# GAT layers of a four-layer graph network: spans that shrink towards the end of a layer, and up to two groups mixed in a step

## The chip, the cores and the metric

The kernel runs on one core of a Trainium2 chip. The metric is the time of one execution on the device in microseconds (us), here the median of three runs. The engines are named as in the profile: TensorE (PE; PEld is its loading of weights), VectorE (DVE), ScalarE (ACT), GpSimd (POOL) and SyncE (SP), which only issues transfers.

## The reference

Four graph layers run one after the other over 3125 nodes of 128 features and 53125 edges sorted by destination `dst`, each with a residual and a layer norm: a weighted neighbour sum, an attention layer with a feed-forward part, a block of two GAT layers, and a second attention layer. The change touches the block of two GAT layers. Cut to what matters:

```python
def _gatv2_layer(x, src, dst, Wl, Wr, att, bias):
    xs = (x @ Wl).reshape(n, HEADS, HID)          # 2 heads of 64
    xd = (x @ Wr).reshape(n, HEADS, HID)
    e = leaky_relu(xs[src] + xd[dst], NEG_SLOPE)
    logits = einsum('ehc,hc->eh', e, att)
    m = segment_max(logits, dst, n)
    alpha = exp(logits - m[dst])
    denom = segment_sum(alpha, dst, n)
    alpha = alpha / (denom[dst] + SOFTMAX_EPS)
    msg = alpha[:, :, None] * xs[src]
    return segment_sum(msg, dst, n).reshape(n, HEADS * HID) + bias
for i in range(2):
    x = relu(pairnorm(_gatv2_layer(x, src, dst, Wl[i], Wr[i], att[i], bias[i])))
```

## The kernel before

The edges, padded, stand in 416 tiles of 128. Four tiles are a group (`G = 4`), so there are 104 groups (`NG`). All synchronisation is written out by hand with semaphores; each engine runs its own program in fixed order.

**Before the first layer.** SP loads indices and, for each group, the `src` values along (`sources`) and four windows of x. The first four groups' loads are issued ahead of `load_rest` (line 407), which then issues on the same queue: the table of relative destinations, the edges' ends, six transfers into `near_dst` (L418), x (L420 and L422), and some thirty weights (L424); then come the sources (L453) and windows (L437) of group 4 and on. In this stage, `send`, TensorE spreads group g+1 before it merges group g, VectorE makes `place`, and GpSimd scatters four times a group with an adding indirect transfer (L561). After the last `place`, VectorE runs `masks` (L862 to L886), which compares each edge's destination with its neighbours' and writes the tables `same_*`, `apart_*`, `touch_*`, `far_*`, `copies`, `whole_*` and `stop_*` that the softmax needs; then it waits for the first product of the layer norm (L1129).

**A GAT layer (`gat`).** Its logits need a softmax over all edges of a node, and a node's edges lie side by side. So the groups are taken in spans of 13 (`SPAN = 13`, 8 spans). Each engine loops over steps; step s does three things:

- It *unites* group s+1: GpSimd has gathered its rows of `xs_table` (L584, four indirect gathers a group) into a ring of 25 slots, SP has loaded windows of `xd_table`, ScalarE has made the one-hot `hotT` (L665, L670), and TensorE adds both into `psZ` (L1346, L1350). VectorE then rates group s (`rate` L970), reduces it (`reduce` L976) and writes its logits (`logit` L982). GpSimd runs up to 8 groups ahead (`AHEAD`).
- If a span's last group was rated 1, 2, 3 or 4 steps ago, it does the piece of the *span's chain* with that lag (`span_at`): `by_row`, `scan_tops`, `top_ends`, `carry_tops` at lag 1; `tops_down`, `shift_by_tops`, `first_tops`, the exponent, `scan_sums` at lag 2; `sum_ends`, `carry_sums`, `sums_down`, `divide` at lag 3; `alphas_up`, `kept_part`, `keep_up` at lag 4. This turns a span's logits into its `alpha`. The pieces pass between TensorE and VectorE.
- It *mixes* group s-17 (`LAG = SPAN + 4`): ScalarE has made its one-hot `hot` (L613 squares, L620), VectorE multiplies (`weigh` L990), TensorE sums (`gathered` L1358), and in the next step VectorE adds the four results into the accumulator (`add`, L1007), each waiting for the one before. Where a span begins, `rescale` (L1074) first scales one column by what `keep_up` left in PSUM.

The last group is rated at step 103, the last is mixed at step 120. In what follows "the tail" is what comes after step 103. After the last add, `pairnorm` begins (L1186). The second layer runs the same `gat` again.

The order in which VectorE takes one step:

```python
for step in range(NG + LAG + 1):
    m = step - LAG
    add = adder(m - 1)
    rate(step)
    # chain pieces scan_tops, shift_by_tops, carry_sums, kept_part
    weigh(m)
    add(0); reduce(step); add(1); add(2); logit(step); add(3)
    # chain pieces carry_tops, scan_sums, divide
```

## Time and profile before

| | us |
|---|---|
| median of three runs | 3528.18 (3522.94 to 3533.16) |
| the profiled execution, its own time | 3523.55 |
| its span in the trace | 3521.6 |
| busy: PE, DVE, ACT, POOL | 2408.0, 1871.7, 1663.6, 2299.9 |

The span is what the trace covers; the own time has 2 us around it. Busy times count instructions alone, without the time in which an engine waits for a semaphore or issues a transfer. A share over the whole span is an average over stages; the rows further down are of single stretches.

### The profile page before, as it was taken

The numbers are of one execution on the slowest core, as the hardware profiler recorded it, in microseconds if no ns is written. First come the engines' busy times: TensorE is split into PE (matmuls) and PEld (weight loads), VectorE is DVE, ScalarE is ACT, GpSimd is POOL, SyncE is SP. The second block draws the span as 40 slices with busy tenths as digits, with TensorE's granted clock in tenths as the row PEclk, the third lists the DMA queues.
The fourth block names the chain that finished last, engine by engine and source line by source line (L and its number), as shares of the span: only waits on it lengthen the run. The fifth ranks groups of instructions, "written<-read, shape, count | busy, mean of one in ns | idle before, by whom it ended". The sixth has DMA issues, their size and how long they took to land.

```text
span 3521.6 us, 60019 instructions
## 1 busy us (share of the span) xinstructions
PE 2408.0 (68%) x13958; PEld 2077.8 (59%) x13958; DVE 1871.7 (53%) x5490; ACT 1663.6 (47%) x3850; POOL 2299.9 (65%) x2115
## 2 busy tenths in 40 slices
PE   3656666664777777785678777467777766777777
PEld 3555555554566666663567666356666645666666
DVE  2222222222467776543566667246766665777763
ACT  2332232231456665333465666346566555665652
POOL 4888888884477777304777773277777507777770
PEclk8565555556899999777887887778888778999996
DMA  8666666664455555205666662466666315555551
GB/s 223 108 106 106 103 104 107 104 91 92 141 155 157 154 158 154 71 0 136 163 154 150 160 157 64 109 161 155 154 155 156 94 38 164 156 158 154 158 150 31
DMA packets 555984, 449.88 MB, mean 128 GB/s; under 512 B 106504, under 2 KB 474678, under 8 KB 555318
## 3 DMA queue, kind: packets, MB, share of 16 engines
q0 software_dynamic: 126464, 191.83, 26.8%
q1 hardware_dynamic: 429366, 256.33, 26.7%
q8 instruction: 57, 0.93, 0.1%
q14 instruction: 97, 0.79, 0.1%
HBM read 395.04 MB, written 52.38 MB: 127 GB/s over the span
## 4 chain that ended last, share of the span: by engine, by line
POOL 23%; issue 11%; PE 8%; DVE 6%; DMA 5%; ACT 1%; DVEq 0%; SPq 0%; POOLq 0%; ACTq 0%
POOL nodebuf L584 13%; POOL rowbuf L548 6%; POOL rowbuf L584 4%; DMA nodebuf<-xs_table,src_idx 2%; PE psA L1346 2%; DMA rowbuf<-kv_table,idx 1%; PE psA L1350 1%; PE psQ L1358 1%; DVE nodebuf L1007 1%; DMA xd_table<-rowbuf 1%; PE psQ L1466 1%; DVE nodebuf L899 1%; DVE msg L990 1%; DVE msg L952 1%; PE psA L1428 0%
## 5 line engine op out<-in xcount | busy, mean ns | idle before, releaser
L548 POOL DMA_INDIRECT rowbuf<-kv_table,idx x832 | 805.5, 968 | 325.0 <-issue 235.6
L584 POOL DMA_INDIRECT nodebuf<-xs_table,src_idx x608 | 592.2, 974 | 376.4 <-DMA xd_table<-rowbuf 191.7
L561 POOL DMA_INDIRECT agg_table<-rowbuf,place x416 | 658.2, 1582 | 170.0 <-issue 120.7
L1268 PE MATMUL psQ<-winbuf,hotT 128*128 128x128 f32 x2496 | 422.2, 321 | 298.6 <-ACT hotT L629 245.9
L1268 PEld LDWEIGHTS psQ<-winbuf,hotT 128*128 128x128 f32 x2496 | 363.8, 224 | 380.6 <-issue 324.0
L629 ACT COPY hotT<-psT 128x512 f32<-128x512 f32 x312 | 182.5, 585 | 832.3 <-PE psT L1258 819.3
L613 ACT ACTIVATE hot<-iota,dst_rel 128x128 f32<-128x128 f32 x1664 | 525.5, 387 | 12.7 <-PE psQ L1358 12.5
L1286 PE MATMUL psA<-hot,msg 128*128 128x128 f32 x1664 | 356.5, 298 | 114.2 <-DVE msg L952 109.8
L899 DVE TENSOR_TENSOR nodebuf<-nodebuf,psA 128x256 f32 x832 | 349.0, 419 | 53.9 <-issue 3.8
L1346 PE MATMUL psA<-nodebuf,ident 128*128 128x260 f32 x608 | 213.6, 485 | 222.9 <-DMA nodebuf<-xs_table,src_idx 220.8
L1286 PEld LDWEIGHTS psA<-hot,msg 128*128 128x128 f32 x1664 | 265.0, 200 | 152.8 <-DVE nodebuf L899 104.1
L1298 PE MATMUL psA<-msg,score 128*128 128x128 f32 x832 | 206.0, 426 | 198.2 <-issue 136.3
L1288 PE MATMUL psA<-hot,score 128*128 128x128 f32 x1664 | 337.3, 286 | 0.0
L970 DVE SCALAR_TENSOR_TENSOR leaky<-psA,att 128x512 f32<-128x512 f32 x208 | 143.5, 690 | 313.9 <-PE psA L1350 303.2
L1298 PEld LDWEIGHTS psA<-msg,score 128*128 128x128 f32 x832 | 179.0, 317 | 221.6 <-issue 221.5
L620 ACT ACTIVATE hot<-hot,ones 128x512 f32<-128x512 f32 x416 | 297.6, 715 | 7.9
L1350 PEld LDWEIGHTS psA<-winbuf,hotT 128*128 128x128 f32 x1664 | 284.0, 240 | 21.7
L920 DVE TENSOR_TENSOR place<-off,src_f 128x4 int32<-128x4 f32 x104 | 17.2, 165 | 515.2 <-DMA agg_table<-rowbuf,place 514.2
L1358 PE MATMUL psQ<-hot,msg 128*128 128x128 f32 x1664 | 271.8, 316 | 20.1 <-DVE msg L990 11.4
L930 DVE TENSOR_TENSOR prod<-rowbuf,psQ 128x512 f32<-128x512 f32 x208 | 143.0, 688 | 258.5 <-DMA rowbuf<-kv_table,idx 256.9
L1346 PEld LDWEIGHTS psA<-nodebuf,ident 128*128 128x128 f32 x608 | 128.7, 235 | 257.1 <-issue 167.4
L1350 PE MATMUL psA<-winbuf,hotT 128*128 128x130 f32 x1664 | 280.2, 324 | 0.0
(227 smaller groups left out, 4218.0 us busy)
## 6 DMA issues: line engine op xcount, KB each, us to landing
winbuf<-xd_table SPq DMA_DIRECT2D x832, 65.0 KB
winbuf<-q_table SPq DMA_DIRECT2D x832, 64.0 KB
nodebuf<-in_src SPq DMA_DIRECT2D x104, 256.0 KB, 3.7
winbuf<-in_x SPq DMA_DIRECT2D x416, 64.0 KB
prod<-rel_table SPq DMA_DIRECT2D x104, 256.0 KB
score<-rel_table SPq DMA_DIRECT2D x104, 256.0 KB
rowbuf<-kv_table,idx POOLq DMA_INDIRECT x832
nodebuf<-xs_table,src_idx POOLq DMA_INDIRECT x608
```

Of the source, the lines that this page charges most:

```text
L548: pool.indirect_dma_start(out=rows[s][:, k * width:(k + 1) * width], out_offset=None, in_=table, in_offset=bass.IndirectOffsetOnAxis(ap=id ...
L561: pool.indirect_dma_start(out=agg_table[k], out_offset=bass.IndirectOffsetOnAxis(ap=place[s][:, k:k + 1], axis=0), in_=rows[s][:, k * D:(k ...
L584: pool.indirect_dma_start(out=slot[:, k, :], out_offset=None, in_=xs_table[n][:, :], in_offset=bass.IndirectOffsetOnAxis(ap=src_idx[:, G * ...
L613: last = nc.scalar.activation(hot[s][:, k, :], iota[:, :], ACT.Square, bias=rel(i, s, k), scale=-1.0)
L899: V.tensor_tensor(d, d, psS[s % 2][:, k], ALU.add).then_inc(ns.acc_written.sem, 1)
L1268: last = mm(psQ[par][:, k * D:(k + 1) * D], hotT[par][:, k, :], window[s][:, k, :], start=True, stop=True)
L1286: last = mm(psS[par][:, k, 0, :], messages(s, k), hot[s][:, k, :], start=True, stop=True)
L1288: last = mm(psS[par][:, k, 1, :], weights(par, k), hot[s][:, k, :], start=True, stop=True)
L1298: last = mm(psA[par][:, k * D:(k + 1) * D], matched[par][:, k, :], msg[par][:, k, :], start=True, stop=True)
L1346: mm(psZ[par][:, k:k + 2, 0:GW], ident[:, :], ring[g % RING][:, k:k + 2, :], start=True, stop=False)
L1350: last = mm(psZ[par][:, k, 0:GW], hotT[par][:, k, :], wide_window[s][:, k, :], start=False, stop=k % 2 == 1)
L1358: last = mm(psQ[m % 2][:, k * P:(k + 1) * P], msg[m % 2][:, k, :], hot[m % SLOTS][:, k, :], start=True, stop=True)
```

## The change

The spans of a layer become 13 groups six times, then 10, 6, 5 and 5: ten spans in place of eight. A list `MIXED_AT`, made when the program is built, says which groups each step mixes: a group may be mixed once its span's last group was rated 5 steps ago (`CHAIN`), one per step before step 88 (`CATCH_UP`) and up to two from there on. So groups 0 to 70 are mixed in the same steps as before (17 to 87). Then:

```
step   88    89    90    91    92    93    94    95    96    97    98    99
mixes  71,72 73,74 75,76 77    78,79 80,81 82,83 84,85 86,87 -     88,89 90,91
step   100   101   102   103   104   105   106   107   108    109     110
mixes  92,93 -     -     94,95 96,97 98    -     -     99,100 101,102 103
```

Step 110 is the last that mixes, in place of 120. The adds of all groups mixed in a step follow in the next step, spread over the four places of `add`. The work buffers of the chain are cut to the rows of the span, two rows of a span for each of its tiles. `rescale` moves from the end of a step to just ahead of the first add of a span and reads a copy in SBUF (`copy_kept`) that is made at lag 4, after `keep_up`. `near_dst` is loaded with one transfer for the six even spans and one for each of the other four, for each of 3 shifts and 2 heads; `masks` works on the six even spans at once and on the other four one by one, and compares the edges' ends span by span.

```diff
-SPAN = 13
-NSPAN = NG // SPAN
-ST = SPAN * G
+SPANS = [13] * 6 + [10, 6, 5, 5]
+EVEN = SPANS.count(SPANS[0])
+NSPAN = len(SPANS)
...
-LAG = SPAN + 4
+CHAIN = 5
+CATCH_UP = 88
...
+MIXED_AT = []
+while sum(len(groups) for groups in MIXED_AT) < NG:
+    done, step = sum(len(groups) for groups in MIXED_AT), len(MIXED_AT)
+    MIXED_AT.append([m for m in range(done, min(done + (2 if step >= CATCH_UP else 1), NG))
+                     if SPAN_START[SPAN_OF[m]] + SPANS[SPAN_OF[m]] - 1 + CHAIN <= step])
...
-                        sp.dma_start(near_dst[h * ST:(h + 1) * ST, n],
-                                     a["dst"][at:at + EPAD].rearrange("(c j p) -> j c p", c=NSPAN, j=ST)).then_inc(s_edges, 16)
+                        sp.dma_start(near_dst[h * ST:(h + 1) * ST, n, 0:EVEN],
+                                     a["dst"][at:at + EVEN * ST * P].rearrange("(c j p) -> j c p", c=EVEN, j=ST)).then_inc(s_edges, 16)
+                        for c in range(EVEN, NSPAN):
+                            first, tiles = at + SPAN_START[c] * G * P, SPAN_TILES[c]
+                            sp.dma_start(near_dst[h * tiles:(h + 1) * tiles, n, c],
+                                         a["dst"][first:first + tiles * P].rearrange("(j p) -> j p", p=P)).then_inc(s_edges, 16)
...
+                for some, rows_ in [(slice(0, EVEN), SR)] + [(slice(c, c + 1), span_rows(c)) for c in range(EVEN, NSPAN)]:
...
+                    for c in range(NSPAN):
+                        first, tiles = SPAN_START[c] * G, SPAN_TILES[c]
+                        for h in range(GHEADS):
...
                         if k == 0:
                             dve.wait_ge(ns.sums_ready.sem, ns.sums_ready.base + m + 1)
-                            if m % SPAN == 0 and m:
-                                dve.wait_ge(sm.rescaled.sem, sm.rescaled.base + m // SPAN)
+                            if m and m == SPAN_START[SPAN_OF[m]]:
+                                rescale(SPAN_OF[m])
+                                dve.wait_ge(sm.rescaled.sem, sm.rescaled.base + SPAN_OF[m])
...
+                def copy_kept(c):
+                    if c > 0:
+                        dve.wait_ge(sm.keep_up.sem, sm.keep_up.base + c)
+                        link(V.tensor_copy(kept_col[c % 2][:, :], psT[1][:, 384:385]))
...
-                for step in range(NG + LAG + 1):
-                    m = step - LAG
-                    add = adder(m - 1)
+                for step in range(STEPS + 1):
+                    adding = [add for m in mixed_at(step - 1) for add in adds(m)]
+
+                    def add(k):
+                        for one in adding[k * len(adding) // G:(k + 1) * len(adding) // G]:
+                            one()
...
-                    if 0 <= m < NG:
+                    for m in mixed_at(step):
                         weigh(m)
```

On SP's queue, in `load_rest` before, from the table of relative destinations to the first weight:

```order
L410 DMA rel_table<-rowspace 104x4x128
L412 DMA endbuf<-in_dst 1x416x1 x4
L418 DMA rowspace<-in_dst 52x8x128 x6
L420 DMA xN<-in_x 128x24x128
L422 DMA xN<-in_x 53x128
L424 DMA W<-in_L_gnn_W 128x128
```

In the changed kernel, at the same place, the last two of six such sets and what follows them:

```order
L442 DMA rowspace<-in_dst 40x128
L442 DMA rowspace<-in_dst 24x128
L442 DMA rowspace<-in_dst 20x128 x2
L438 DMA rowspace<-in_dst 52x6x128
L442 DMA rowspace<-in_dst 40x128
L442 DMA rowspace<-in_dst 24x128
L442 DMA rowspace<-in_dst 20x128 x2
L444 DMA xN<-in_x 128x24x128
L446 DMA xN<-in_x 53x128
L448 DMA W<-in_L_gnn_W 128x128
```

So 24 transfers of 40, 24 and 20 rows stand ahead of x, with the same rows of `dst` in all.

VectorE, a step without a chain piece before (`leaky` is rate's output, `msg` weigh's, `nodebuf` the accumulator; the ISA rows are address arithmetic):

```order
L970 SCALAR_TENSOR_TENSOR leaky<-psA,att 128x512
L990 TENSOR_TENSOR msg<-nodebuf,alpha 128x512
L1007 ISA
L1007 TENSOR_TENSOR nodebuf<-nodebuf,psQ 128x128
L976 TENSOR_REDUCE raw<-leaky 128x4x2
L1007 ISA
L1007 TENSOR_TENSOR nodebuf<-nodebuf,psQ 128x128
L1007 ISA
L1007 TENSOR_TENSOR nodebuf<-nodebuf,psQ 128x128
L982 TENSOR_TENSOR logits<-raw,psA 128x4x2
L1007 ISA
L1007 TENSOR_TENSOR nodebuf<-nodebuf,psQ 128x128
```

The changed kernel, step 93 of a layer, from the `reduce` on; two `weigh` and two adds stand ahead of it, two more adds behind it:

```order
L1015 TENSOR_REDUCE raw<-leaky 128x4x2
L1047 ISA
L1047 TENSOR_TENSOR nodebuf<-nodebuf,psQ 128x128
L1047 ISA
L1047 TENSOR_TENSOR nodebuf<-nodebuf,psQ 128x128
L1047 ISA
L1047 TENSOR_TENSOR nodebuf<-nodebuf,psQ 128x128
L1047 ISA
L1047 TENSOR_TENSOR nodebuf<-nodebuf,psQ 128x128
L1022 TENSOR_TENSOR logits<-raw,psA 128x4x2
L1047 ISA
L1047 TENSOR_TENSOR nodebuf<-nodebuf,psQ 128x128
```

Two adds stand now at each place where there was one.

VectorE in the tail before, group 91's adds between the `weigh` of 92 and of 93:

```order
L296 TENSOR_LOAD first_dst
L990 TENSOR_TENSOR msg<-nodebuf,alpha 128x512
L1007 ISA
L1007 TENSOR_TENSOR nodebuf<-nodebuf,psQ 128x128
L1007 ISA
L1007 TENSOR_TENSOR nodebuf<-nodebuf,psQ 128x128
L1007 ISA
L1007 TENSOR_TENSOR nodebuf<-nodebuf,psQ 128x128
L1007 ISA
L1007 TENSOR_TENSOR nodebuf<-nodebuf,psQ 128x128
L296 TENSOR_LOAD first_dst
L990 TENSOR_TENSOR msg<-rowbuf,alpha 128x512
```

The changed kernel, behind the last chain: groups 99 and 100 are weighed, then 101 and 102, and only then the adds of 99 begin, with the rescaling first:

```order
L1114 TENSOR_TENSOR keep<-open_sum,psT 1x2
L1119 COPY kept_col<-psT 128x1
L1031 TENSOR_TENSOR msg<-rowbuf,alpha 128x512
L1031 TENSOR_TENSOR msg<-nodebuf,alpha 128x512
L316 TENSOR_LOAD first_dst x2
L1031 TENSOR_TENSOR msg<-nodebuf,alpha 128x512 x2
L323 TENSOR_LOAD first_i
L1126 ISA
L1126 TENSOR_SCALAR nodebuf<-nodebuf,kept_col 128x1
L1047 ISA
```

Four `weigh` stand ahead of group 99's adds.

## Rows read from the trace of the kernel before

**Rows 1.** The page, part 4: the chain that ended last, shares by engine
```profile
POOL 23%; issue 11%; PE 8%; DVE 6%; DMA 5%; ACT 1%; DVEq 0%; SPq 0%; POOLq 0%; ACTq 0%
```

**Rows 2.** Stretches, both layers: us; busy of PE, PEld, DVE, ACT, POOL; clock, DMA
```profile
2082.75:2162.25 79.50, 56.64 (x355) 50.29 (x353) 54.40 (x154) 51.92 (x121) 54.65 (x57) 0.89 0.50 127
2162.25:2214.05 51.80, 34.53 (x174) 29.39 (x173) 38.24 (x115) 27.87 (x73) 0.00 (x0) 0.67 0.00 1
2718.53:2799.78 81.25, 60.03 (x358) 53.03 (x356) 54.68 (x154) 51.71 (x121) 55.49 (x55) 0.84 0.49 122
2799.78:2851.47 51.69, 33.73 (x174) 28.72 (x173) 38.36 (x117) 27.87 (x73) 0.00 (x0) 0.66 0.00 1
```

**Rows 3.** Waits, 2082.75 to 2162.25: who waited for whom, us, times, longest
```profile
DVE leaky L970 <- PE psA L1350: 16.8, 11, 3.9
```

**Rows 4.** Timeline, VectorE: start, us, instruction; one step of the first layer
```profile
2127.85 0.69 DVE L970 SCALAR_TENSOR_TENSOR leaky<-psA,att 128x512 f32<-128x512 f32 x1 [0.45 <-PE psA L1350]
2128.46 0.68 DVE L990 TENSOR_TENSOR msg<-nodebuf,alpha 128x512 f32<-128x512 f32 x1
2129.05 0.28 DVE L1007 TENSOR_TENSOR nodebuf<-nodebuf,psQ 128x128 f32 x1
...
2129.85 0.70 DVE L1007 TENSOR_TENSOR nodebuf<-nodebuf,psQ 128x128 f32 x2
...
2131.09 0.69 DVE L970 SCALAR_TENSOR_TENSOR leaky<-psA,att 128x512 f32<-128x512 f32 x1
```

**Rows 5.** Timeline, VectorE: a span's chain, groups 91 to 95
```profile
2098.00 0.69 DVE L970 SCALAR_TENSOR_TENSOR leaky<-psA,att 128x512 f32<-128x512 f32 x1
2098.99 0.42 DVE L1012 TENSOR_TENSOR_SCAN rowspace<-apart_fwd,psT 104x128 f32<-104x128 bf16 x1 [0.30 <-PE psT L1363]
...
2104.46 0.36 DVE L1021 TENSOR_TENSOR_SCAN top_back<-stop_bwd,psT 1x104 f32<-1x104 bf16 x1 [2.32 <-PE psT L1371]
...
2121.95 0.69 DVE L970 SCALAR_TENSOR_TENSOR leaky<-psA,att 128x512 f32<-128x512 f32 x1 [0.86 <-PE psA L1350]
```

**Rows 6.** Timeline, VectorE: two `weigh` in the tail
```profile
2188.65 0.69 DVE L990 TENSOR_TENSOR msg<-rowbuf,alpha 128x512 f32<-128x512 f32 x1
...
2190.93 0.69 DVE L990 TENSOR_TENSOR msg<-rowbuf,alpha 128x512 f32<-128x512 f32 x1
```

**Rows 7.** Timeline, ScalarE: the squares of one group
```profile
2128.54 1.26 ACT L613 ACTIVATE hot<-iota,dst_rel 128x128 f32<-128x128 f32 x4
```

**Rows 8.** Timeline, TensorE: half a `unite`, and two mixed groups
```profile
2119.97 1.94 PE L1350 MATMUL psA<-winbuf,hotT 128*128 128x130 f32 x8
...
2139.08 1.05 PE L1358 MATMUL psQ<-hot,msg 128*128 128x128 f32 x8
...
2184.80 2.05 PE L1358 MATMUL psQ<-hot,msg 128*128 128x128 f32 x8 [0.79 <-ACT hot L620]
```

**Rows 9.** Timeline, SP's queue: transfers of `load_rest`, then a window
```profile
32.17 4.63 SPq L418 DMA_DIRECT2D rowspace<-in_dst  x6
...
38.25 5.96 SPq L422 DMA_DIRECT2D xN<-in_x  x1
...
46.55 0.43 SPq L424 DMA_DIRECT2D Wkvq<-in_L_gnn_Wq  x1
...
60.18 1.89 SPq L437 DMA_DIRECT2D winbuf<-in_x  x4
```

**Rows 10.** Timeline, GpSimd: its first scatter after the pause
```profile
72.61 1.55 POOL L561 DMA_INDIRECT agg_table<-rowbuf,place  x1 [11.43 <-DVE place L920]
```

**Rows 11.** Timeline, VectorE in `masks` and behind, then GpSimd
```profile
804.57 1.22 DVE L867 TENSOR_TENSOR touch_fwd<-rowspace 104x1024 bf16<-104x1024 int32 x1
...
817.20 0.27 DVE L886 TENSOR_SCALAR last_stop<-last_whole 1x8 f32<-1x8 f32 x1
...
855.41 0.69 DVE L1129 TENSOR_TENSOR xN<-psA,xN 128x512 f32<-128x512 f32 x1 [34.07 <-PE psA L1428]
804.79 2.42 POOL L561 DMA_INDIRECT agg_table<-rowbuf,place  x1 [0.30 <-issue]
```

More of the change, by code:

```diff
@@ L105, in gnn_program @@
         keep = sb("keep", [1, GHEADS])
+        kept_col = [sb(f"kept_col{i}", [P, 1]) for i in range(2)]
         halves = sb("halves", [1, GHEADS, D])
@@ L886, in masks @@
+                for c in range(NSPAN):
+                    end = SPAN_START[c] * G + SPAN_TILES[c] - 1
+                    last = V.tensor_tensor(last_whole[:, c:c + 1], ends_i[:, 2, end:end + 1], ends_i[:, 0, end:end + 1], ALU.is_equal)
+                link(last)
                 link(V.tensor_scalar(last_stop[:, :], last_whole[:, :], BIG, -BIG, ALU.mult, ALU.add))
@@ L1414, in gat @@
                 unite(0)
-                for step in range(NG + LAG):
+                for step in range(STEPS):
                     for lag, piece in ((1, by_row), (2, tops_down), (3, sum_ends), (4, alphas_up)):
```

206 lines of the change are left out of this document (115 added, 91 removed).

## The prediction

> **What bounds the kernel now.** I read the page (which stages carry the chain), then stretches of the two GAT layers, then the VectorE's instructions and waits in them, and last SP's transfers at the start. A "step" is one pass of the loops in `gat`: `unite` of one group, mixing of an earlier one. On the VectorE it starts with `rate`, and I number it by that group.
>
> The chain is mostly GpSimd's [rows 1]: its gathers set the pace. The reader should see what happens at the end of a layer. While the last groups arrive (steps 88 to 103: 79.5 us in the first layer, 81.25 in the second) the VectorE works only 54.4 of 79.5 us [rows 2], and 16.8 us of the rest are waits for `unite` before `rate` [rows 3]. After group 103 GpSimd is silent, and 51.80 and 51.69 us follow [rows 2]: the part that the change wants to shorten.
>
> What a step costs where nothing is awaited: 3.24 us from `rate` to `rate`, with `weigh` 0.60, and adds that depend on each other 0.42 apart (two are 0.70) [rows 4]. A span's chain: its four steps took 2121.95 - 2098.00 = 23.95 us; less 4 x 3.24 and the waits of 2.32 and 0.86, which belong to gathers, the chain costs 7.8 us of VectorE [rows 4, 5]. In the tail a mixed group costs 2.28 us of VectorE, from one `weigh` to the next [rows 6].
>
> **The change, term by term.**
>
> *Moved groups.* By the diff's rule, step 88 begins at group 71 in both kernels. Through step 103 the old one mixes up to 86 (16 groups), the new one up to 95 (25 groups: 12 steps with two, one with one, and 97, 101 and 102 with none). Of 17 groups left behind the last `unite` 8 remain: 9 x 2.28 = 20.5 us leave the tail. That is the gain as it reads.
>
> *What steps 88 to 103 now cost the VectorE.* 16 x 3.24 = 51.8. Nine more `weigh`: 5.4. Eight more sets of four adds at 4 x 0.42 = 1.68 (the second group's have no `reduce` or `logit` to fill their gaps): 13.4. Three steps without adds, whose `reduce` and `logit` fill nothing: 0.66 each, 2. Spans now end at groups 87, 93 and 98 in this stretch: three chains of 7.8 and the new `copy_kept` (0.3 by the smallest instructions' length), 24; before there was one, hidden under the gathers. TensorE works in order and has two products ahead of each chain piece; I put `by_row` 1 us late twice and `tops_down` and `sum_ends` a little, 3 in all. Sum 100. The gathers still ask for 79.5 only, so the VectorE becomes the bound and group 103 is through 20.5 us later (18.75 in the second layer). ScalarE, busy 51.92 of 79.5 [rows 2], gets nine times four squares (1.26 [rows 7]) and a relu that I put no higher: at most 23 more, 75 of 100, so it hides.
>
> *The tail.* Weigh 8 x 0.60 = 4.8. Adds of groups 94 to 103, 10 x 1.6 = 16. The last chain 7.5 (carries over 40 columns in place of 104). Its waits for TensorE: steps 106 and 107 have little or nothing to mix meanwhile; I take 4 for `tops_down` behind two products, `sum_ends`, `alphas_up` and `keep_up`, which now must end before group 99. Groups 99 to 103 come as two, two, one: `weigh` of 102 waits for the product of 100 and stands ahead of the adds of 99. A product takes 2.05 us at the lower clock level, which the tail shows in part (granted clock 0.67), and 1.05 at the upper [rows 2, 8]: 2 x 2.05 less one weigh is 3.5, and 1 more ahead of the last adds. Rescaling and last wait: 1.3. Sum 38 against 51.8: -13.6.
>
> A layer: +20.5 - 13.6 = +7, and +18.75 - 13.6 = +5. Bounds: with no TensorE wait at all 97 and 29, so -5 and -7; with each double step held 0.75 us by its products and every wait at the lower clock, 109 and 41, so +19 and +17. I stay between, nearer the first, since chain and adds are rows and only the waits are judged.
>
> The Trainium skill ("VectorE: DVE Perf Modes", its section on the TRN2 errata) gives an SBUF operation 58 cycles plus one per column, with no term for partitions: smaller spans don't make the 128-column operations cheaper. On partitions the trace agrees: a scan of 104x128 took 0.42 us and one of 1x104 0.36 [rows 5]. By that page's figure a chain (15 operations of 128 columns at 0.19 us, four short ones) is an estimated 3.7 us, and each layer would come 8 us lower than my sum, at -1 and -3. The rows are twice that; I keep them.
>
> *The loads at the start.* `load_rest` issues 30 transfers of `dst` in place of 6, on SP's queue, ahead of x, the weights, and the sources and windows of group 4. Six took 4.63 us, the small load of x 5.96 (the queue was full), a weight 0.43, and the first window of group 4 started only at 60.18 [rows 9]. GpSimd then waited 11.43 us, until 72.61 [rows 10], for group 3, which TensorE merges behind group 4's window. After that GpSimd issues without a pause to the end of this stage, so a delay here passes on whole. Twenty-four more at 0.43 are 10.3 us; the bytes are the same, so part of the 5.96 drains meanwhile: I take +8. Bounds: 10.3 less 5.96 and a quarter of 4.63, +3; 24 at 4.63 / 6, +18.
>
> *Masks.* 22 instructions become 115. They ran from 804.57 to 817.47, 12.9 us, and the VectorE later waited 34.07 us [rows 11]. The long ones (1024 columns, 1.22) become one of 768 and four of 128 at about 0.28 (as an add of 128 columns [rows 4]), the edge compares 40 small ones that I put at 0.15: 25 us in all, 12 more, hidden by the 34.07; without that cover they would cost the 12. Beside them one of GpSimd's scatters took 2.42 us [rows 11], in a stage that GpSimd sets. If they are stretched as long again, +2.5; if the small ones stretch nothing, 0: I take +1.
>
> The Trainium skill ("SBUF — State Buffer", the "DVE blocks DMA" trap) says that some VectorE operations lock GpSimd out of a shared port pair, so that it can't write descriptors. The stretched row agrees.
>
> The first six spans, the lookahead and the ring stay as they are, in steps where the gathers ask for more than 3.24 us and a chain; `copy_kept`'s wait is made up there.
>
> **Sum.** 8 + 1 + 7 + 5 = +21 on the profiled execution's own 3523.55: 3544.6. That execution stands 4.6 below the median of the runs (3528.18); between the two bases I say 3547.
>
> **Rivals.**
>
> *It gains (0.13).* The VectorE keeps the gathers' pace in steps 88 to 103. For it: 25.1 us of that stretch it isn't busy. Then group 103 doesn't slip, both tails lose 13.6, and with 9 at the start the time is 3505. It decides where a chain in this stretch costs 1 us in place of 8. Against it: the nine groups alone, 5.4 + 13.4, fill the waits for `unite` [rows 3] before the two added chains come.
>
> *Level (0.22).* SP's transfers go under in the full queue (+3) and TensorE is ready nearly each time, half-way to the lower bound: layers +1 and -1. About 3527. For it: 5.96 us of queue wait, and a TensorE busy 56.64 of 79.5 [rows 2]. Against it: TensorE's fixed order, with two products ahead of each piece.
>
> *TensorE is the bound (0.10).* A double step holds a `unite` and two products; at the lower clock a product is 2.05 and the second half of a `unite` 1.94 [rows 8], near 8 in all, against 5.5 of the VectorE. Layers +19 and +17: 3569. For it: the clock was 0.89 and 0.84 in this stretch, so some of it ran low. Against it: it was higher here, with TensorE busier, than in the tail (0.67) [rows 2].
>
> *The forecast (0.55)*: 3530 to 3562.
>
> **How the numbers follow.** A measurement of this kernel tells about 0.3%, 10.6 us, from no change. Faster: the first rival and an edge of the second, 0.15. Same: the rest of the second and the low edge of the forecast, 0.25. Slower: 0.60. The range leaves out most of the first rival and the top of the third: 3516 to 3570.
>
> **What would show it.** Group 4's first window on SP near 68 in place of 60.18, GpSimd's row of 72.61 near 80. `rate` of 103 some 100 us after `rate` of 88, with hardly a wait for `unite` between, and GpSimd pausing there. The last add 38 us behind step 103, groups 99 to 103 in about 15 of them. Masks near 25 us, the wait behind them near 22. If steps 88 to 103 take 80, the first rival holds and my price of chains or adds is wrong; if double steps wait for products each time, the third holds.

## The result, and the profile after

The changed kernel takes 3560.37 us (median of five runs, 3548.44 to 3564.72) where the kernel before takes 3524.45 in the same comparison: a ratio of 1.0093, with a 95% interval of 1.0071 to 1.0116. It is slower, as forecast, but by 36 us between the medians (33 by the ratio) and not by 19 to 21. The profiled execution took 3560.37 too.

I read the traces at the same instructions of the VectorE. The last column is what each stretch, from the instruction above to this one, grew, in us:

| instruction | before | after | change of the stretch |
|---|---|---|---|
| masks begin | 804.57 | 810.31 | +5.7 |
| `rate` of group 88, first layer | 2082.75 | 2100.78 | +12.3 |
| `rate` of group 103 | 2159.13 | 2203.02 | +25.9 |
| `pairnorm` | 2214.05 | 2245.47 | -12.5 |
| `rate` of group 88, second layer | 2719.04 | 2743.74 | -6.7 |
| `rate` of group 103 | 2796.66 | 2848.37 | +27.0 |
| `pairnorm` | 2851.47 | 2890.51 | -12.7 |
| last instruction | 3518.09 | 3555.06 | -2.1 |

The start gives 5.7, the two layers 13.4 and 14.3, and the three other stretches 3.5 together. They hold mostly unchanged work (and the masks and steps 0 to 87, with the new copy of `kept_col`), and they scatter: from the first mask to `rate` of 88 passed 1290.5 us here, and 1297.8 and 1286.6 in two later runs (e5, e6) whose code is the same up to there. The kernel before took 1278.2, and 1284.8 in e8, so whether a few of the 12.3 belong to the change stays open. So each stretch below is compared from an instruction inside the layer, and times of whole kernels only by their ratio.

The page of the changed kernel, part 4, shares of the chain that ended last ([rows 1] before):

```profile
POOL 23%; issue 11%; DVE 7%; PE 7%; DMA 4%; ACT 1%; DVEq 1%; SPq 0%; POOLq 0%; ACTq 0%
```

The VectorE's share grew by a point. Where, the stretches tell: after, from `rate` of 88 to `rate` of 103 and from there to `pairnorm`, both layers (columns as in [rows 2]; there the first stretch ends with step 103, 3 us later than its `rate`):

```profile
2100.78:2203.02 102.24, 74.85 (x483) 64.60 (x481) 80.26 (x245) 66.32 (x164) 57.67 (x56) 0.86 0.41 100
2203.02:2245.47 42.45, 22.02 (x118) 19.42 (x118) 26.15 (x82) 11.83 (x33) 0.00 (x0) 0.58 0.00 1
2743.74:2848.37 104.63, 76.90 (x486) 66.64 (x484) 80.57 (x245) 65.45 (x163) 58.18 (x57) 0.84 0.39 97
2848.37:2890.51 42.14, 21.92 (x118) 19.32 (x118) 26.14 (x81) 11.82 (x33) 0.00 (x0) 0.58 0.00 1
```

The same two stretches of the kernel before:

```profile
2082.75:2159.13 76.38, 54.37 (x340) 48.52 (x339) 51.47 (x146) 49.93 (x116) 54.65 (x57) 0.89 0.53 132
2159.13:2214.05 54.92, 36.80 (x190) 31.15 (x188) 41.17 (x123) 29.87 (x78) 0.00 (x0) 0.69 0.00 1
```

The VectorE (the third busy time) is busy 28.8 us longer in a stretch that grew by 25.9. Of its 24.9 us of idle time 22.0 are still there, so nearly all that was added lies on its path. What it now waits for there, VectorE's waits after, first layer (us, times, longest; [rows 3] before):

```profile
DVE leaky L1009 <- issue: 4.4, 8, 0.6
DVE kept_col L1119 <- PE psT L1471: 4.0, 2, 3.7
DVE nodebuf L1047 <- DVE nodebuf L1047: 2.2, 11, 0.2
DVE rowspace L1070 <- PE psT L1441: 1.6, 2, 0.8
```

No wait is put down to `unite` any more, where there were 16.8 us. In its place stand pauses without a releaser before `rate`, and the new `copy_kept` waiting for TensorE. A step with two groups and the next `rate`, timeline of the VectorE after ([rows 4] is the single step, 3.24):

```profile
2134.10 0.69 DVE L1009 SCALAR_TENSOR_TENSOR leaky<-psA,att 128x512 f32<-128x512 f32 x1 [0.51 <-issue]
2134.71 1.28 DVE L1031 TENSOR_TENSOR msg<-nodebuf,alpha 128x512 f32<-128x512 f32 x2
...
2140.44 0.69 DVE L1009 SCALAR_TENSOR_TENSOR leaky<-psA,att 128x512 f32<-128x512 f32 x1 [0.52 <-issue]
...
2202.82 0.16 DVE L1119 COPY kept_col<-psT 128x1 f32<-128x1 f32 x1 [3.71 <-PE psT L1471]
```

The step takes 6.34 us (with one `rescale` in it), and the last row is what delays `rate` of 103 itself. That wait hides one for `unite`. TensorE after, around it (L1465 is `alphas_up`, L1404 ends the `unite` of 103, L1471 is `keep_up`):

```profile
2197.64 0.19 PE L1464 MATMUL psT<-ident,rowspace 40*1 40x2 f32 x2 [4.57 <-DVE rowspace L1109]
...
2199.91 1.94 PE L1404 MATMUL psA<-winbuf,hotT 128*128 128x130 f32 x8
2201.78 1.01 PE L1471 MATMUL psT<-keep,halves 1*128 1x1 f32 x4
```

TensorE stood 4.57 us for `divide`, and only then made `unite`, which ends at 2201.85; the copy adds about 1 us to it. The tail ([rows 5, 6] before), VectorE after:

```profile
2208.10 0.41 DVE L1054 TENSOR_TENSOR_SCAN rowspace<-apart_fwd,psT 40x128 f32<-40x128 bf16 x1 [2.40 <-PE psT L1418]
...
2216.15 0.35 DVE L1070 SCALAR_TENSOR_TENSOR rowspace<-far_fwd,psT,rowspace 40x128 f32<-40x128 bf16 x1 [2.08 <-PE psT L1441]
...
2232.94 0.69 DVE L1031 TENSOR_TENSOR msg<-nodebuf,alpha 128x512 f32<-128x512 f32 x1 [1.58 <-PE psQ L1412]
2234.64 0.69 DVE L1031 TENSOR_TENSOR msg<-nodebuf,alpha 128x512 f32<-128x512 f32 x1 [1.01 <-PE psQ L1412]
```

Chain pieces wait behind two products each, and `weigh` of 101 and 102 wait for the products of 99 and 100. From `rate` of 103 to the first `weigh` of the last span pass 27.0 us, and 15.4 from there to `pairnorm`, 3.08 for each of five groups.

GpSimd's last gather of the first layer, timeline after:

```profile
2174.26 0.95 POOL L608 DMA_INDIRECT nodebuf<-xs_table,src_idx  x1 [0.30 <-issue]
```

and before:

```profile
2153.51 0.95 POOL L584 DMA_INDIRECT nodebuf<-xs_table,src_idx  x1 [0.30 <-issue]
```

Before, `rate` of 103 follows the end of that gather by 4.7 us; after, by 27.8. The gathers of a layer took 530 to 535 us in both and GpSimd nowhere paused for the ring: what is late is the VectorE's backlog, not the gathers.

The start, SP's queue and then GpSimd's row after ([rows 9, 10] before):

```profile
31.67 0.34 SPq L438 DMA_DIRECT2D rowspace<-in_dst  x1
32.06 3.68 SPq L442 DMA_DIRECT2D rowspace<-in_dst  x4
...
47.06 3.66 SPq L446 DMA_DIRECT2D xN<-in_x  x1
...
66.58 1.89 SPq L461 DMA_DIRECT2D winbuf<-in_x  x4
```

```profile
77.39 1.55 POOL L585 DMA_INDIRECT agg_table<-rowbuf,place  x1 [18.25 <-issue]
```

The window is 6.4 later (66.58 for 60.18), GpSimd 4.8, and the masks 5.7. Masks after, their first row and the layer norm's first row behind them ([rows 11] before):

```profile
810.31 0.95 DVE L894 TENSOR_TENSOR touch_fwd<-rowspace 104x768 bf16<-104x768 int32 x1
...
860.96 0.69 DVE L1182 TENSOR_TENSOR xN<-psA,xN 128x512 f32<-128x512 f32 x1 [24.02 <-PE psA L1488]
```

### The profile page after: what moved, and what is told of

The parts are those of the page before. It is cut to its first block, busy times and chain, and to the rows that moved or that the text cites. A ratio compares the mean times of both kernels' runs of the same rounds, so it can differ in the third digit from the quotient of the medians.

```text
span 3558.6 us, 60584 instructions
## 1 busy us (share of the span) xinstructions
PE 2408.5 (68%) x14110; PEld 2073.9 (58%) x14110; DVE 1907.7 (54%) x5705; ACT 1664.2 (47%) x3862; POOL 2304.6 (65%) x2115
## 4 chain that ended last, share of the span: by engine, by line
POOL 23%; issue 11%; DVE 7%; PE 7%; DMA 4%; ACT 1%; DVEq 1%; SPq 0%; POOLq 0%; ACTq 0%
POOL nodebuf L608 13%; POOL rowbuf L572 6%; POOL rowbuf L608 3%; DVE nodebuf L1047 2%; PE psQ L1412 1%; DMA rowbuf<-kv_table,idx 1%; DMA nodebuf<-xs_table,src_idx 1%; DVE msg L1031 1%; DMA xd_table<-rowbuf 1%; PE psA L1400 1%; PE psA L1404 1%; DMA rowbuf<-xs_table,src_idx 1%; PE psQ L1526 1%; DVE nodebuf L928 1%; PE psA L1488 0%
## 5 line engine op out<-in xcount | busy, mean ns | idle before, releaser
L637 ACT ACTIVATE hot<-iota,dst_rel 128x128 f32<-128x128 f32 x1664 | 523.6, 386 | 24.9 <-PE psQ L1412 24.9
L1400 PE MATMUL psA<-nodebuf,ident 128*128 128x260 f32 x608 | 222.3, 501 | 203.0 <-DMA nodebuf<-xs_table,src_idx 197.4
L1404 PEld LDWEIGHTS psA<-winbuf,hotT 128*128 128x128 f32 x1664 | 284.7, 241 | 22.6
L1412 PEld LDWEIGHTS psQ<-hot,msg 128*128 128x128 f32 x1664 | 239.7, 222 | 71.6 <-issue 59.5
L1404 PE MATMUL psA<-winbuf,hotT 128*128 128x130 f32 x1664 | 279.7, 323 | 0.0
```

Source lines behind the costliest of these rows:

```text
L637: last = nc.scalar.activation(hot[s][:, k, :], iota[:, :], ACT.Square, bias=rel(i, s, k), scale=-1.0)
L1404: last = mm(psZ[par][:, k, 0:GW], hotT[par][:, k, :], wide_window[s][:, k, :], start=False, stop=k % 2 == 1)
L1412: last = mm(psQ[m % 2][:, k * P:(k + 1) * P], msg[m % 2][:, k, :], hot[m % SLOTS][:, k, :], start=True, stop=True)
```

## The experiments

Each was timed in five rounds (e3, e7, e8 and e9 in ten) beside the kernel before. In the table "stretch" is `rate` 88 to `rate` 103 and "tail" `rate` 103 to `pairnorm`, first and second layer.

| kernel | us | ratio to before (95%) | stretch | tail |
|---|---|---|---|---|
| before | 3524 to 3534 | | 76.4, 77.6 | 54.9, 54.8 |
| changed | 3560.37 | 1.0093 (1.0071, 1.0116) | 102.2, 104.6 | 42.5, 42.1 |
| e1 even spans, two per step | 3545.01 | 1.0045 (1.0027, 1.0063) | 87.7, 87.0 | 56.2, 56.0 |
| e2 `near_dst` late | 3547.25 | 1.0047 (1.0029, 1.0065) | 104.8, 103.0 | 42.4, 42.1 |
| e3 one chain more, one per step | 3535.76 | 1.0019 (1.0007, 1.0032) | 77.5, 76.5 | 54.8, 54.0 |
| e4 one chain less | 3556.07 | 1.0074 (1.0061, 1.0087) | 91.4, 92.2 | 50.4, 49.6 |
| e5 single tail | 3553.89 | 1.0067 (1.0052, 1.0082) | 102.4, 105.0 | 38.3, 37.1 |
| e6 interleaved | 3554.33 | 1.0069 (1.0056, 1.0082) | 99.3, 100.7 | 41.1, 40.8 |
| e7 four doubles | 3535.87 | 1.0015 (1.0004, 1.0025) | 79.4, 79.4 | 56.8, 56.7 |
| e8 before, `near_dst` late | 3521.45 | 0.9974 (0.9963, 0.9985) | 79.2, 74.6* | 55.0, 54.8 |
| e9 doubles earlier | 3529.69 | 0.9997 (0.9985, 1.0008) | 83.7, 85.5 | 48.6, 48.8 |
| e10 spans of 8 | 3508.30 | 0.9929 (0.9911, 0.9947) | 78.6, 78.3 | 43.0, 42.3 |
| e11 spans of 8, `near_dst` late | 3498.54 | 0.9904 (0.9889, 0.9919) | 76.1, 79.3 | 42.4, 42.4 |
| e12 loads apart | 3552.48 | 1.0054 (1.0039, 1.0068) | 96.8, 97.4 | 40.1, 39.9 |

*e8's layers are those of before; its two stretches, 2.8 longer and 3.0 shorter, show how far one trace can be trusted for a single layer.

**e1, the steps of two without the added chains.**

```diff
-SPANS = [13] * 6 + [10, 6, 5, 5]
+SPANS = [13] * 8
```

> The changed kernel with eight even spans of 13 again; groups are still mixed by the list, one per step before step 88 and up to two from there. Mixed through step 103: 91 groups (nine steps with two), so 13 are left and not 22. Loads at the start and masks are as before the change. My theory (from step 88 on the VectorE is the bound, and an added chain costs it 8 us): steps 88 to 103 take 51.8 for sixteen steps, 5.4 and 13.4 for nine more groups, 7.8 for one chain, 1 for TensorE, and 4.5 for nine stalls of 0.5 between the two weigh of a step, 84 in all against 79.5 and 81.25 before; the tail 7.8 + 4 for the chain and its waits, 13 groups at 2.28 and 2 more, 43.5 against 51.8. About -4 and -5.5 a layer, so about 3515 where the kernel before has 3524.5. Rival 1, two groups in a step cost time by themselves (TensorE, or stalls), whatever the spans: 95 or more for steps 88 to 103 and a time of 3535 or more. Rival 2, the moved groups lie wholly under the gathers: steps 88 to 103 stay at 79.5, the time is 3506.

(The text miscounts: the kernel before leaves 17 groups for the tail, so four are moved and not nine, by nine steps of two, and five steps up to 103 mix nothing.) Windows of e1, first layer:

```profile
2093.38:2181.10 87.72, 63.98 (x384) 56.90 (x383) 62.50 (x177) 52.81 (x123) 56.16 (x57) 0.84 0.48 118
2181.10:2237.31 56.21, 29.44 (x142) 25.38 (x142) 32.83 (x96) 24.99 (x68) 0.00 (x0) 0.58 0.00 0
```

My theory gave 3515, it is 3545. Against before each layer costs 12.6 and 10.5 us, nearly as much as in the changed kernel, with no added chain: rival 1 is nearer. (By the ratio e1 is 16 us slower, less than the 23 of the two layers in its one trace, whose execution lay 7 above the median.) Timeline of e1, the VectorE in two steps of two, and VectorE and TensorE in the tail:

```profile
2155.42 0.69 DVE L1009 SCALAR_TENSOR_TENSOR leaky<-psA,att 128x512 f32<-128x512 f32 x1 [0.50 <-issue]
...
2161.39 0.69 DVE L1009 SCALAR_TENSOR_TENSOR leaky<-psA,att 128x512 f32<-128x512 f32 x1 [0.50 <-issue]
...
2197.26 1.29 DVE L1031 TENSOR_TENSOR msg<-nodebuf,alpha 128x512 f32<-128x512 f32 x2
...
2204.49 3.79 PE L1412 MATMUL psQ<-hot,msg 128*128 128x128 f32 x16 [2.69 <-DVE nodebuf L1047]
...
2206.59 0.69 DVE L1031 TENSOR_TENSOR msg<-rowbuf,alpha 128x512 f32<-128x512 f32 x1 [0.50 <-PE psQ L1412]
2208.32 0.69 DVE L1031 TENSOR_TENSOR msg<-rowbuf,alpha 128x512 f32<-128x512 f32 x1 [1.03 <-PE psQ L1412]
```

Three things are to be seen. A step of two costs 5.97 us, while a gathered group arrives every 5.0 (16 in 79.5, [rows 2]): the VectorE no longer makes up for a chain's 8 us. In the tail the chain stands alone and takes 2197.26 - 2181.10 = 16.2 us, with no group mixed beside it, where before 22.0 pass with five. Behind it thirteen groups take 40.05, 3.08 each, against 2.28 from `weigh` to `weigh` in [rows 6] and 32.9 for the same thirteen before, from 2181.17 on: both `weigh` stand ahead of the adds that free the PSUM for TensorE's next product, so TensorE waits 2.69 for the VectorE and then the VectorE for TensorE.

**e2, the 30 transfers into `near_dst` behind the first stage's fetches.**

```diff
             turns(sp, fetch_sources, load_rest)
+            load_near_dst()
```

(`load_near_dst` holds the loop over `near_dst` that stood in `load_rest`.)

> The changed kernel with only this moved: the 30 transfers into near_dst are issued behind the loop that fetches the groups' sources and windows, in place of ahead of x and the weights. My theory (these transfers delay the first window of group 4, on which GpSimd waits): the window starts at about 52 in place of 66.6, GpSimd's wait of 18.25 shrinks to 4 or less, and the time falls by 11 or more against the changed kernel (the 6.4 that the change added, and what six transfers had cost before), to about 3548. The masks have 24 us of cover left behind them, so they may start late without a price. Rival, the start is bound by something else behind that window (x, the weights, the merging by TensorE): less than 3 us, 3557 or more. Other rival: the masks now start late by more than the 24 us, since the transfers end only after the last fetch, and the time grows.

Timeline of GpSimd in e2, its first longer wait:

```profile
64.71 1.55 POOL L589 DMA_INDIRECT agg_table<-rowbuf,place  x1 [6.31 <-DVE place L953]
```

The first window of group 4 starts at 53.16, GpSimd's row stands at 64.71 and not 77.39, and the masks start 13.6 us earlier (796.76). By the ratios the gain is 0.46%, 16 us, against 11 expected. The wait behind the masks, 24.14, still hides all.

**e3, one added chain, never two groups in a step.**

```diff
-SPANS = [13] * 6 + [10, 6, 5, 5]
+SPANS = [13] * 6 + [9, 9, 8]
-CATCH_UP = 88
+CATCH_UP = 1000
```

> The changed kernel with spans of 13 six times, then 9, 9 and 8, and never more than one group mixed in a step: nine chains in place of eight, groups mixed in the same steps as before the change, 24 transfers into near_dst in place of 6. My theory: an added chain costs nothing where one group is mixed in a step, since steps 88 to 103 leave the VectorE 25 us; the layers stay within 1 us each of those before, and only the start costs 4 to 5. About 3529 where the kernel before has 3524.5. Rival, an added chain costs its 8 us wherever it stands (it holds up rate, and so the ring of gathered rows): 16 more, 3545.

Windows of e3, first layer:

```profile
2096.60:2174.05 77.45, 60.53 (x365) 53.56 (x364) 56.67 (x169) 46.46 (x111) 55.23 (x57) 0.82 0.54 129
2174.05:2228.85 54.80, 36.12 (x186) 30.74 (x185) 41.27 (x126) 32.05 (x84) 0.00 (x0) 0.65 0.00 1
```

From `rate` of 88 to `pairnorm` the layers are 0.9 longer and 1.9 shorter than before: most of two chains stand in the first layer's stretch (169 instructions for 146) and it does not grow by more than traces scatter. A chain's price is hidden as long as steps mix one group. In time, 0.19% for the 4 to 5 us expected. The start costs a little less than expected: masks at 807.45, +2.9.

**e4, the changed kernel with one chain less.**

```diff
-SPANS = [13] * 6 + [10, 6, 5, 5]
+SPANS = [13] * 6 + [9, 9, 8]
```

> As the changed kernel, but with spans of 13 six times, then 9, 9 and 8: two groups per step from step 88 on, one chain fewer in steps 88 to 103, one group more left for the tail (nine and not eight), the last span of 8 and not 5. My theory (each chain costs 8 us where the VectorE is the bound): steps 88 to 103 take 94 to 97 in place of 102.2 and 104.6, the tail 44 in place of 42.4, the start 1.5 less. About 14 less than the changed kernel, 3546. Rival, the two groups per step cost the time and the chains are hidden in it: steps 88 to 103 stay above 100, and the time is 3558 or more.

Windows of e4, first layer:

```profile
2094.38:2185.78 91.40, 66.55 (x416) 58.22 (x416) 69.21 (x201) 59.87 (x147) 54.14 (x54) 0.87 0.43 108
2185.78:2236.13 50.35, 26.14 (x133) 23.12 (x132) 30.22 (x94) 16.46 (x46) 0.00 (x0) 0.56 0.00 1
```

The stretch is 10.8 and 12.4 us shorter, but with one chain and one mixed group less. A second group costs a step 2.73 (5.97 less 3.24), which leaves 8.1 and 9.7 for the chain: among steps of two it costs its 8 or a little more. But the tail takes 50 and not 44: eight groups in steps of two behind the last chain, and the chain held up by the last double step's adds and products. The time is 3556 in place of 3546, and its interval overlaps that of the changed kernel; neither text was right in its sum.

**e5, no step of two after step 103.**

```diff
-    MIXED_AT.append([m for m in range(done, min(done + (2 if step >= CATCH_UP else 1), NG))
+    MIXED_AT.append([m for m in range(done, min(done + (2 if CATCH_UP <= step < NG else 1), NG))
```

> The changed kernel, but with two groups mixed in a step only in steps 88 to 103; from step 104 on one per step. What the runs so far showed: in the tail of the even spans with two per step, thirteen groups took 40.05 us, 3.08 each, where the kernel before needs 2.28. Theory A (in a step of two, both weigh stand ahead of the adds of the two earlier groups, TensorE's next product needs the PSUM that those adds free, and so the two engines wait for each other): eight groups are left behind step 103, five of them behind the last chain, and one per step gives them back 0.8 each: tail 36 to 39 in place of 42.4 and 42.1, steps 88 to 103 as they are (102 to 105), time 6 to 12 less than the changed kernel's. Theory B (the price of two lies in the register loads alone, 0.5 us per step of two): 2 us less per layer at most. Theory C (chain and product latency set the tail, not the order): no change, or longer by the added steps.

The tail falls by 4.2 and 5.0, to 38.3 and 37.1, and the stretch stays: the size that theory A gave, so steps of two in the tail cost that much, which theory B (2 us) does not reach. Where it falls is another matter. VectorE in e5, the first row of `tops_down`'s piece and the first `weigh` of the last span:

```profile
2223.64 0.35 DVE L1070 SCALAR_TENSOR_TENSOR rowspace<-far_fwd,psT,rowspace 40x128 f32<-40x128 bf16 x1 [0.51 <-PE psT L1441]
...
2236.60 0.69 DVE L1031 TENSOR_TENSOR msg<-rowbuf,alpha 128x512 f32<-128x512 f32 x1 [0.17 <-DVE kept_col L1119]
```

Up to that `weigh` pass 24.2 and 22.3 us in place of 27.0 and 26.7, behind it 14.1 and 14.8 in place of 15.4 and 15.5. So 2.8 and 4.4 come from the chain, whose pieces no longer stand behind two groups (0.51 of wait for 2.08), and only 1.4 and 0.6 from the groups behind it, where theory A had put five of its eight 0.8. The granted clock, 0.54 and 0.63 for 0.58 twice, does not explain it: the first layer is shorter at a lower one. In time it is 0.26%, 9 us; the two intervals overlap, so it is the tails that show it.

**e6, the second `weigh` behind the first group's adds.**

```diff
-                    for m in mixed_at(step):
+                    for m in mixed_at(step)[:1]:
                         weigh(m)
                     add(0)
                     if step < NG:
                         reduce(step)
                     add(1)
+                    for m in mixed_at(step)[1:]:
+                        weigh(m)
                     add(2)
```

> The changed kernel, but in a step that mixes two groups the VectorE's second weigh stands behind the four adds of the first earlier group, not ahead of them; groups, spans and steps are as changed. Theory A (both weigh ahead of the adds make VectorE and TensorE wait for each other): the tail falls from 42.4 to 36 to 39, and steps 88 to 103, where such waits are short, from 102.2 and 104.6 by 0 to 3; time 8 to 16 less than the changed kernel's. Theory B (register loads): no change at all, since the loads stay. Theory C (TensorE's order sets the tail): no change.

The tail falls by 1.4 and 1.3 only, the stretch by 2.9 and 3.9. In the tail all of it lies behind the chain (14.0 twice in place of 15.4 and 15.5; ahead of it 27.1 and 26.8). So the order of `weigh` and adds, theory A's mutual wait, is worth 1.4 of the 4.2 to 5.0 that e5 gave; the rest is the chain behind two groups, which e6 leaves as it was. In time the two intervals overlap again.

**e7 and e9, even spans, two per step only in steps 100 to 103, or 96 to 103.**

```diff
-SPANS = [13] * 6 + [10, 6, 5, 5]
+SPANS = [13] * 8
-CATCH_UP = 88
+CATCH_UP = 100
-    MIXED_AT.append([m for m in range(done, min(done + (2 if step >= CATCH_UP else 1), NG))
+    MIXED_AT.append([m for m in range(done, min(done + (2 if CATCH_UP <= step < NG else 1), NG))
```

(e9 has `CATCH_UP = 96`.)

> Eight even spans, and two groups mixed only in steps 100 to 103; everywhere else one per step; loads and masks as before the change. Four groups are moved out of the tail (thirteen are left where the kernel before has seventeen), with no added chain. Theory (a moved group costs 2.7 us where it goes, 2.28 us where it came from, and gains only what it fills of the VectorE's pause under the gathers): the VectorE is 8 us behind the gathers after the chain of group 90, recovers 1.8 in each single step up to 99, and then loses 1 in each of four double steps: rate of 103 comes 3 to 5 later than before, the tail is 54.9 less 4 x 2.28, 45.8. Each layer gains 4 to 6, the time is 3514 to 3521 beside 3529.8 for the kernel before. Rival: moved groups never gain, each layer stays within 1 us of before.

> As the run with four moved groups (even spans, at most two per step, one per step in the tail), but two groups per step from step 96 on and not from step 100: the same four groups are moved, with six double steps (96 to 101), and steps 102 and 103 mix nothing. What the last run showed: from rate of 103 to the first weigh of the last span the kernel before takes 22.0 us with four groups mixed beside the chain, and the run with four moved groups 24.1, since the eight adds and two products of its last double steps stand in front of the chain; with nothing left in front of it the even spans with two per step everywhere took 16.2. Theory (a group mixed beside the tail's chain lies half in the waits of that chain, so moving it away gives 1.5 and not 2.28, and only where it is done before the chain begins): rate of 103 comes 1 to 4 later than before, then 16.2 and 32.8: 49 for the tail in place of 54.9. A gain of 2 to 5 per layer, time 3520 to 3526 beside 3530. Rival: no gain, because what the tail loses the last steps ahead of it take: within 1 us of before per layer.

Windows of e7, first layer:

```profile
2102.74:2182.15 79.41, 58.17 (x364) 51.65 (x364) 56.02 (x158) 53.35 (x126) 55.18 (x55) 0.89 0.53 128
2182.15:2238.99 56.84, 30.87 (x165) 26.29 (x164) 37.82 (x114) 25.83 (x68) 0.00 (x0) 0.69 0.00 1
```

and of e9:

```profile
2084.59:2168.26 83.67, 60.19 (x386) 53.31 (x384) 61.52 (x176) 53.06 (x126) 55.94 (x57) 0.92 0.51 123
2168.26:2216.89 48.63, 27.02 (x142) 22.82 (x142) 32.64 (x96) 25.74 (x68) 0.00 (x0) 0.68 0.00 1
```

e7's stretch grew by 3.0 and 1.8, where 3 to 5 was said, but its tail did not shrink, it grew by 1.9: I had counted four groups out of it at 2.28. From `rate` of 103 to the first `weigh` of the last span passed 22.04 us before, with five groups weighed in it (step 103's own and four more), and 24.13 in e7 with two, both in step 103, and the adds of the step before. e9 moves the same four earlier and its tail is the 49 expected, but its stretch is 7.3 and 7.9 longer and not 1 to 4: I had forgotten the 8 us that the VectorE is behind after the chain of group 90, which six steps of 5.97 can't make up (`rate` waits for `unite` once behind that chain in the second layer, and not at all in the first). e9 comes out level with before (0.9997), and e7 0.15% slower: four moved groups give nothing, the rival of both texts.

**e8, the kernel before with `near_dst` late** (the edit of e2).

> The kernel before the change, with its six transfers into near_dst issued behind the loop of the first stage's fetches. In the changed kernel moving its 30 brought the first window of group 4 from 66.6 to 53.2 and the masks 13.6 us forward. Theory (the time of these issues on SP's queue, no more): the window starts at 53 in place of 60.2, GpSimd's row at 65 in place of 72.6, the time falls by 7 to 8 to about 3522. Rival, the six transfers lie in a queue that is full of x anyway: the small load of x takes 4.2 to 6 either way and the gain is 4 or less.

The window starts at 54.16, GpSimd's row stands at 66.06, the masks begin 7.0 earlier (797.57): a gain of 0.26%, 9 us, as the theory said.

**e10, spans of 8 in one-group steps, and e11, the same with `near_dst` late.**

```diff
-SPANS = [13] * 6 + [10, 6, 5, 5]
+SPANS = [8] * 13
-CATCH_UP = 88
-RING = 25
+CATCH_UP = 1000
+RING = 20
...
-                for buf, room in ((nodebuf[:, NPAD:], 18), (rowbuf, 7)) for j in range(room)]
+                for buf, room in ((nodebuf[:, NPAD:], 18), (rowbuf, 2)) for j in range(room)]
...
-        leaky = [sb(f"leaky{i}", [P, G, D]) for i in range(2)]
+        fold = to_spare[:, 0:D]
+        leaky = [rowbuf[:, (6 + i) * G * D:(7 + i) * G * D].rearrange("p (k f) -> p k f", k=G) for i in range(2)]
...
```

(What is left out puts `fold` where `leaky[0]` served as a work buffer once, ahead of the layers.)

> Thirteen even spans of 8, one group per step everywhere, mixed 12 steps after its rating and not 17; the ring of gathered rows has 20 slots in place of 25 (12 + 8 groups ahead, as 17 + 8 before), and the buffer of rate's output and one small product are laid into memory that is free there. So the last span has eight groups and the tail twelve in place of seventeen, without any step of two; there are thirteen chains in place of eight, all in steps where the gathers ask for 5.0 us and the VectorE needs 3.24 and 8 us of chain per 8 steps, 4.24. Theory (the pause under the gathers pays for a chain, and the tail for every group behind the last chain): the gathers set the pace of all 104 steps, rate of 103 is at most 2 later than before, the tail 22.0 and eight groups at 2.28 and 3.2, 43.4, in place of 54.9. Each layer gains 9 to 11; time 3507 to 3512 beside 3530. Rival 1: more chains cost 8 us each in the VectorE or hold up TensorE: five more chains a layer, up to 40 slower a layer. Rival 2: a shorter ring makes GpSimd wait.

> The even spans of 8 as in the run with them, and the six transfers into near_dst issued behind the first stage's loop of fetches. Theory: both gains add, since one lies in the first 75 us and the other in the tails: 7 to 9 below the run with spans of 8, about 3500 beside 3530. Rival: the masks, now over thirteen spans, become late: their wait behind them, 34 us before, must stay above 0, else the gain shrinks.

Windows of e10, both layers:

```profile
2097.26:2175.86 78.60, 56.96 (x378) 49.86 (x377) 57.91 (x174) 50.51 (x119) 54.83 (x57) 0.90 0.55 132
2175.86:2218.88 43.02, 30.80 (x150) 26.29 (x149) 32.31 (x99) 20.07 (x53) 0.00 (x0) 0.58 0.00 1
2718.63:2796.94 78.31, 57.04 (x384) 49.94 (x382) 58.21 (x174) 49.40 (x117) 55.80 (x57) 0.91 0.53 130
2796.94:2839.20 42.26, 26.47 (x143) 22.28 (x142) 32.06 (x100) 20.96 (x56) 0.00 (x0) 0.68 0.00 1
```

A tail as short as the changed kernel's, at 43 and 42, behind a stretch as short as that of before plus 2.2 and 0.7: the layers gain 9.7 and 11.9, the kernel 0.71% by the ratio, 21.5 us between the medians (3529.82 for the kernel before). Neither rival holds: five more chains a layer cost nothing that a trace shows, and GpSimd's gathers nowhere wait longer than 0.3 us for the shorter ring. e11 takes 3498.54, another 9.8 by the medians (7 to 9 were said); its masks began only 3.4 earlier than e10's, so of those 9.8 a part is scatter, and the two intervals overlap a little. The wait behind its masks is 28.43, so they are not late. It is the fastest version: 0.96% under the kernel before by the ratio, 31 us by the medians.

**e12, e6 with the second group's registers loaded just before its first add.** The edit, against e6:

```diff
-                def adds(m):
-                    firsts = load_firsts(DVE, m)
+                def adds(m, early):
+                    firsts = load_firsts(DVE, m) if early else []
                     def add(k):
                         if k == 0:
+                            if not early:
+                                firsts.extend(load_firsts(DVE, m))
...
-                    adding = [add for m in mixed_at(step - 1) for add in adds(m)]
+                    adding = [add for i, m in enumerate(mixed_at(step - 1)) for add in adds(m, i == 0)]
```

> The run with interleaved weigh and adds (3554.3; steps 88 to 103 in 99.3 and 100.7 us), and in it the second group's four destinations are loaded into registers just before its first add, not together with the first group's at the step's start; single steps are untouched. The profile showed 0.50 us of idle time without a releaser before rate in most steps that had begun with two loads, six to nine such per layer in steps 88 to 103. Theory A (the two loads in a row are what rate waits behind, and one can run ahead beside the other work): those pauses go and nothing comes in their place, 3 to 5 us less per layer, 3546 to 3549. Theory B (each load costs the VectorE's queue its time wherever it stands): the pause moves from rate to the second group's first add, as long or longer, and the time stays within 3 us.

VectorE's waits before `rate` in the first layer's stretch, e6:

```profile
DVE leaky L1009 <- issue: 3.2, 6, 0.6
```

and e12:

```profile
DVE leaky L1009 <- issue: 0.6, 3, 0.2
```

The pauses go, and the stretch falls by 2.5 and 3.3, the tail by 0.9: theory A. By the ratios (1.0069, 1.0054) that is 5 us; the intervals overlap, so it is the stretches that show it.

## Why the prediction was right, and where its sizes were off

*Slower, by the layers and the start: right.* The mechanism held: the VectorE paces steps 88 to 103, the gathers don't, and the tail gives back about half of what the stretch loses. The size did not hold. The layers cost 28 us where the sum had 12, and 3560.37 lies 1.6 us under the upper end of the forecast's 3530 to 3562: the time is inside by the width of the range.

*Steps 88 to 103: "Sum 100", +20.5 and +18.75. Mis-sized.* Measured from `rate` to `rate` the stretch grew by 25.9 and 27.0. Counted as the sum counts, with step 103's own work, it took 104.9 and 107.3. The allowance of 3 for `by_row`, `tops_down` and `sum_ends` was right: the waits before those pieces' VectorE rows were 2.6 and 3.9. What the sum lacked were two terms that it put at nothing: 4.4 us of pauses at the start of steps behind two register loads (e12 removes most of them), and the wait of `copy_kept`, which I had at 0.3 in this stretch without any. It was 4.0 and 4.1, with 0.4 more before the next `rate`, nearly all of it in step 102, where nothing is mixed and TensorE makes `unite` only behind `alphas_up`. Together that is 8.8, and the sum missed by 4.9 and 7.3, so its other terms were some 2 to 4 us too high; that part of the nearness is luck.

*What I made of the 25 us of idle time.* I gave 24 of the 100 to three chains. e3 shows a chain free while steps mix one group, and e1 that nine steps of two without any added chain cost most of the loss: 12.6 and 10.5 per layer of 13.4 and 14.3 by the traces, 16 of some 27 us by the times. It takes both: a step of two needs 5.97 against 5.0 for a group's gathers, so that after step 88 neither a chain's 8 us (e4: 8 to 10 by the traces) nor the second groups are made up.

*"GpSimd pausing there": wrong.* It never paused: no gather waited longer than 0.3 us. The eight groups of lookahead, 40 us of gathers, took up a backlog of 27.8.

*The tail: 38 for 51.8, -13.6. Nearly right*, measured -12.5 and -12.7 (behind step 103's own work 39.8 and 39.5). The chain's waits were 2.40, 2.08, 0.80, 0.54 and 1.10, 6.9 in all, where I took 4; the waits for products were 1.58, 1.01 and 0.58, 3.2 in all, where I took 4.5. The two errors partly cancel. That steps of two are themselves dear there (e5: 4.2 and 5.0 in the tail, most of it in the chain) was in the sum only as those two terms, without my seeing that it was a choice of the change and avoidable.

*Start: +8; measured +5.7.* The window came at 66.58 (said 68), the row at 77.39 (said 80). *Masks:* 23.2 us long (said 25), the wait behind them 24.02 (said 22), and no microsecond passed on (said 1): from the first mask to the layer norm's row passed 50.65 us after and 50.84 before.

*The sum* +21 became +37 in the trace: layers 28 in place of 12, start 6 in place of 9, and 3.5 of jitter.

*The rivals.* "It gains" falls with 102 and 105 us. "Level" falls as well. "TensorE is the bound" gave 3569, nearest to the measured time, but not for its reason: TensorE was busy 74.85 of 102.24 us and itself waited 16.9 for the VectorE's adds, double steps took about 6 us and not 8 where no chain stood in them, and e12 gains by moving loads of the VectorE alone. What is true in it is TensorE's fixed order, in the chain's pieces and in step 102.

The estimate from the figure of the Trainium skill ("VectorE: DVE Perf Modes", TRN2 errata) would have put the layers at -1 and -3. (It counted the two added chains; with all four that the sum holds per layer it would have been 16 us lower, not 8.) The rows of the changed kernel agree with those of before and not with it: scans of 48 rows by 128 columns still take 0.41 and 0.39, the reciprocal of 40 rows 0.94. The same section of the Trainium skill says that this figure comes out too low for single operations, and gives 151 cycles plus one per column for a float32 add; by that an add of 128 columns is an estimated 0.29 us, and the rows have 0.28 to 0.29. That smaller spans don't make them cheaper, by that page's rule, the trace does bear out.

## What to carry to other kernels

Idle time under the pace-setter pays for work only as far as a step stays shorter than the pace: compare the longest kind of step, with its waits, to the arrival interval (here 5.97 to 5.0), and not the sum of busy times to the stretch. To shorten a drain, shorten the lag everywhere, where each step has room (spans of 8: -21.5 us), and not by a catch-up at the end. Look at what stands ahead of each piece of a chain between two engines that work in fixed order: two groups in a step put two products ahead of it, and behind the chain they made the engines wait for each other (3.08 us per group in e1, 2.53 before).

## What the runs showed that I had not expected

- Two register loads in a row at a step's start left 0.50 us of idle time before the next instruction, 8 times for 4.4 us in one stretch; with the second set loaded apart it was 0.6 in all. With one set at the start, in e12, no pause before `rate` was longer than 0.2.
- A mixed group beside the tail's chain costs 1.2 us of the path (five take 22.04 - 16.16 = 5.9; I had reckoned with 1.5 for four), behind the chain 2.5 (thirteen in 32.4 to 33.0 over four kernels), and 3.08 in steps of two.
- 24 small transfers made group 4's window 6.4 us late and not 10.3; the small load of x behind them took 3.66 in place of 5.96. The six transfers of before cost 7.0 us of the masks' start (e8).
- The granted clock differed between tails by causes that no run separates: 0.69 and 0.68 before, 0.58 twice in the changed kernel, 0.54 and 0.63 in e5, 0.58 and 0.68 in e10, whose two tails took 43.02 and 42.26 us all the same.
